# Middle node phase: the second of two rounds half a round behind the first

## What was changed

The two rounds of a pair no longer go step by step together. Round 1 runs half a round behind round 0: an engine takes a few steps of the first half of one round (divide to gates) and a few steps of the second half of the other (hidden transposes to the rows for layer 2) in turn. A half step `half(i, x, j, y)` does the first half of turn i of round x and the second half of turn j of round y. There are 15 half steps: the first has only a first half in it, the last only a second half, and the 13 between have both. The steps of a round, their tiles, the shapes and the numbers are the same. The transfers are issued round by round in the new order.

```diff
--- before.py
+++ after.py
@@ -1274,7 +1274,7 @@
             for g in range(0, NB, per):
                 yield 4 * h + g // per, g, min(per, NB - g)
 
-        PER = 20
+        PER, FIRST = 20, 10
 
         with nc.Block() as block:
             @block.gpsimd
@@ -1323,17 +1323,19 @@
                     hold(sp, sp_passed, (sem[h]["h_done"], i + 2))
                     sp.dma_start(tr[2 * i + h], eb[h][:, :, :]).then_inc(sem[h]["stored_h"], 16)
 
-                with sp.Fori(0, TURNS - 1) as i:
-                    for h in range(2):
+                def half(i, h, more):
+                    if more:
                         load(i, h)
-                    for h in range(2):
-                        store_x(i, h)
-                    for h in range(2):
-                        store_h(i, h)
-                for h in range(2):
-                    store_x(TURNS - 1, h)
-                for h in range(2):
-                    store_h(TURNS - 1, h)
+                    store_x(i, h)
+                    store_h(i, h)
+
+                half(0, 0, True)
+                with sp.Fori(0, TURNS - 2) as i:
+                    half(i, 1, True)
+                    half(i + 1, 0, True)
+                half(TURNS - 2, 1, True)
+                half(TURNS - 1, 0, False)
+                half(TURNS - 1, 1, False)
                 for h in range(2):
                     sp.wait_ge(sem[h]["stored_x"], 16 * (TURNS + 1))
                     sp.wait_ge(sem[h]["stored_h"], 16 * (TURNS + 1))
@@ -1418,35 +1420,38 @@
                     dve.sem_inc(sem[h]["h_done"], 1)
                     divide(0, h, Chain(dve, sem[h]["chain"]))
 
-                def round_pair(i, more):
-                    c = [Chain(dve, sem[h]["chain"], i, PER) for h in range(2)]
-                    for h in range(2):
-                        c[h].n = 2
-                    for h in range(2):
-                        first_sum(i, h, c[h])
-                    for h in range(2):
-                        first_norm(i, h, c[h])
-                    for h in range(2):
-                        wide(i, h, c[h], LOW, "mapped_low").then_inc(sem[h]["ff_low"], 1)
-                    for h in range(2):
-                        wide_end(i, h, c[h])
-                    for h in range(2):
-                        gate(i, h, c[h])
-                    for h in range(2):
-                        second_sum(i, h, c[h])
-                    for h in range(2):
-                        second_norm(i, h, c[h])
-                    if more:
-                        for h in range(2):
-                            divide(i + 1, h, c[h])
-                    for h in range(2):
-                        conv_rows(i, h, c[h])
-                    for h in range(2):
-                        assert c[h].n == (PER + 2 if more else PER), c[h].n
-
-                with dve.Fori(0, TURNS - 1) as i:
-                    round_pair(i, True)
-                round_pair(TURNS - 1, False)
+                def half(i, x, j, y, more=True):
+
+                    cx, cy = (Chain(dve, sem[h]["chain"], 0 if k is None else k, PER) for h, k in ((x, i), (y, j)))
+                    cx.n, cy.n = 2, FIRST
+                    if i is not None:
+                        first_sum(i, x, cx)
+                        first_norm(i, x, cx)
+                    if j is not None:
+                        second_sum(j, y, cy)
+                    if i is not None:
+                        wide(i, x, cx, LOW, "mapped_low").then_inc(sem[x]["ff_low"], 1)
+                    if j is not None:
+                        second_norm(j, y, cy)
+                    if i is not None:
+                        wide_end(i, x, cx)
+                    if j is not None:
+                        if more:
+                            divide(j + 1, y, cy)
+                        conv_rows(j, y, cy)
+                        assert cy.n == (PER + 2 if more else PER), cy.n
+                    if i is not None:
+                        gate(i, x, cx)
+                        assert cx.n == FIRST, cx.n
+
+                half(0, 0, None, 1)
+                half(0, 1, 0, 0)
+                with dve.Fori(1, TURNS - 1) as i:
+                    half(i, 0, i - 1, 1)
+                    half(i, 1, i, 0)
+                half(TURNS - 1, 0, TURNS - 2, 1)
+                half(TURNS - 1, 1, TURNS - 1, 0, more=False)
+                half(None, 0, TURNS - 1, 1, more=False)
 
             @block.scalar
             def _(act):
@@ -1490,26 +1495,32 @@
                     inverse_root(s, c, stat[h][:, 0, :], log[h][:, 0, :]).then_inc(sem[h]["rooted2"], 1)
 
                 act.wait_ge(weights, 16 * W)
-                with act.Fori(0, TURNS) as i:
-                    c = [Chain(act, sem[h]["achain"], i, 4) for h in range(2)]
-                    for h in range(2):
-                        copy_out(i, h, "turned1", "out1")
-                    for h in range(2):
-                        root(i, h, c[h])
-                    for h in range(2):
-                        copy_out(i, h, "turned2", "out2", True)
-                    for h in range(2):
-                        gates(i, h, c[h])
-                    for h in range(2):
-                        hidden_out(i, h, LOW, "turned_low", "out_low")
-                    for h in range(2):
-                        hidden_out(i, h, HIGH, "turned_high", "out3")
-                    for h in range(2):
-                        root2(i, h, c[h])
-                    for h in range(2):
-                        copy_out(i, h, "turned4", "out4")
-                    for q in c:
-                        q.close()
+                def half(i, x, j, y):
+
+                    cx, cy = (Chain(act, sem[h]["achain"], 0 if k is None else k, 4) for h, k in ((x, i), (y, j)))
+                    cy.n = 3
+                    if i is not None:
+                        copy_out(i, x, "turned1", "out1")
+                    if j is not None:
+                        hidden_out(j, y, LOW, "turned_low", "out_low")
+                        hidden_out(j, y, HIGH, "turned_high", "out3")
+                    if i is not None:
+                        root(i, x, cx)
+                        copy_out(i, x, "turned2", "out2", True)
+                    if j is not None:
+                        root2(j, y, cy)
+                        cy.close()
+                        copy_out(j, y, "turned4", "out4")
+                    if i is not None:
+                        gates(i, x, cx)
+                        assert cx.n == 3, cx.n
+
+                half(0, 0, None, 1)
+                half(0, 1, 0, 0)
+                with act.Fori(1, TURNS) as i:
+                    half(i, 0, i - 1, 1)
+                    half(i, 1, i, 0)
+                half(None, 0, TURNS - 1, 1)
 
             @block.tensor
             def _(pe):
@@ -1560,28 +1571,32 @@
 
                 pe.wait_ge(ident_ready, 1)
                 pe.wait_ge(weights, 16 * W)
-                with pe.Fori(0, TURNS) as i:
-                    for h in range(2):
-                        hold(pe, pe_passed, (sem[h]["h_done"], i + 1))
-                        turn(i, h, "ns_done", xn, "turned1")
-                    for h in range(2):
-                        two_maps(i, h, 3, FEAT, proj_s, proj_v, "out1", "projected")
-                    for h in range(2):
-                        turn(i, h, "normed", xn, "turned2")
-                    for h in range(2):
-                        wide_map(i, h, LOW, "out2", "mapped_low")
-                    for h in range(2):
-                        wide_map(i, h, HIGH, "ff_low", "mapped_high")
-                    for h in range(2):
-                        turn_hidden(i, h, LOW, "gated", "turned_low")
-                    for h in range(2):
-                        turn_hidden(i, h, HIGH, "out_low", "turned_high")
-                    for h in range(2):
-                        narrow_map(i, h)
-                    for h in range(2):
-                        turn(i, h, "xl_done", out, "turned4")
-                    for h in range(2):
-                        two_maps(i, h, 2, CONV_ROW, l1_s, l1_v, "out4", "mapped3")
+                def half(i, x, j, y):
+
+                    if i is not None:
+                        hold(pe, pe_passed, (sem[x]["h_done"], i + 1))
+                        turn(i, x, "ns_done", xn, "turned1")
+                    if j is not None:
+                        turn_hidden(j, y, LOW, "gated", "turned_low")
+                    if i is not None:
+                        two_maps(i, x, 3, FEAT, proj_s, proj_v, "out1", "projected")
+                    if j is not None:
+                        turn_hidden(j, y, HIGH, "out_low", "turned_high")
+                        narrow_map(j, y)
+                    if i is not None:
+                        turn(i, x, "normed", xn, "turned2")
+                        wide_map(i, x, LOW, "out2", "mapped_low")
```

(11 more changed lines are left out.)

## The program it belongs to

```python
ns = segment_sum(vs * a) ; nv = segment_sum(vv * a)         # sums over edges; a is divided by its own sum
ps, pv = _eq_lin(ns, nv, proj_ws, proj_bs, proj_wv)
x = node_input + _merge(ps, pv)
s2, v2 = _eq_ln(x, ln2_w0, ln2_b0, ln2_w1)
fs, fv = _eq_lin(s2, v2, f1_ws, f1_bs, f1_wv)
fs = fs * a0 ; fv = fv * a0[:, :, None]
sc = silu(fs[:, :M0])
fv = fv * sigmoid(fs[:, M0:])[:, :, None]
os_, ov = _eq_lin(sc, fv, f2_ws, f2_bs, f2_wv)
out = x + _merge(os_ * a0, ov * a0[:, :, None])
x_mid = _layernorm(node_input + out)                        # the input of layer 2
h_s = x_mid_s @ lin1_ws * a0 / sqrt(64)                     # rows that layer 2 gathers by edge
h_v = einsum('nci,cd->ndi', x_mid_v, lin1_wv) * a0 / sqrt(32)
```

## Where the time went without the edit

| what | us |
|---|---|
| median of three runs | 11012.36 (10998.35 to 11036.51) |
| the profiled execution, its time | 11035.36 |
| the profiled execution, its span | 11033.6 |
| PE busy in the span | 8536.8 (77%) |
| DVE busy in the span | 8101.6 (73%) |
| POOL busy in the span | 6405.9 (58%) |
| ACT busy in the span | 6008.1 (54%) |

### Its profile

One profiled execution on the slowest core, in us unless ns is written; L12 is line 12 of the kernel. 1 busy time (PEld: TensorE's weight loads), 2 busy tenths in 40 slices (PEclk: granted clock), 3 DMA queues, 4 the chain that ended last, 5 costly groups with the idle time before them and its releaser, 6 DMA issues. The chain is left out here.

```text
span 11033.6 us, 200234 instructions
## 1 busy us (share of the span) xinstructions
PE 8536.8 (77%) x51550; PEld 6919.0 (63%) x51550; DVE 8101.6 (73%) x20461; ACT 6008.1 (54%) x14698; POOL 6405.9 (58%) x5659
## 2 busy tenths in 40 slices
PE   5788888888888888853777676688888888888866
PEld 3566666666666666643667555566666666666656
DVE  5788787778787777777777555577777777777744
ACT  2677777777777767740000122466666666666642
POOL 0777777777777777753888200255555555555520
PEclk7999999999999999986888666799999999999988
DMA  3333333333333333333555201244444444444443
GB/s 100 93 106 105 104 106 104 106 104 105 105 106 104 105 103 104 103 99 113 173 174 171 69 27 35 87 148 150 148 147 150 149 148 149 148 148 149 148 123 103
DMA packets 1025157, 1301.85 MB, mean 118 GB/s; under 512 B 356442, under 2 KB 662016, under 8 KB 1024516
## 3 DMA queue, kind: packets, MB, share of 16 engines
q1 hardware_dynamic: 773636, 838.93, 23.8%
q0 software_dynamic: 251136, 459.61, 16.8%
HBM read 830.83 MB, written 467.10 MB: 118 GB/s over the span
## 5 line engine op out<-in xcount | busy, mean ns | idle before, releaser
L1689 POOL DMA_INDIRECT conv_src<-conv_table,conv_pair x1872 | 1921.1, 1026 | 1636.4 <-DVE conv_prod L1852 1067.3
L1780 ACT ACTIVATE conv_scaled<-conv_onehot,conv_pair 128x128 f32<-128x128 f32 x5592 | 1659.4, 387 | 1159.7 <-DVE conv_onehot L1818 1120.6
L669 POOL DMA_INDIRECT att_dstg<-dst_table,att_rec x1680 | 1802.5, 1073 | 512.2 <-issue 510.1
L669 POOL DMA_INDIRECT att_srcg<-src_table,att_rec x1680 | 1766.6, 1052 | 528.5 <-issue 502.3
L728 PE MATMUL att_banks<-att_ident,att_ch 128*128 128x128 f32 (+1 forms) x5004 | 717.7, 280 | 774.1 <-ACT att_chT L817 774.1
L728 PEld LDWEIGHTS att_banks<-att_ident,att_ch 128*128 128x128 f32 (+1 forms) x5004 | 555.8, 139 | 983.9 <-ACT att_chT L817 873.0
L1722 PE MATMUL conv_banks<-conv_w_last,conv_hid 64*128 64x224 f32 x1858 | 627.3, 419 | 568.3 <-DVE conv_prod L1852 567.0
L1735 PE MATMUL conv_banks<-conv_prod,conv_onehot 128*128 128x192 f32 x3712 | 1059.9, 369 | 0.0
L1182 PE MATMUL attend_banks<-attend_wm,attend_onehot 128*128 128x168 f32 x4160 | 751.8, 349 | 393.9 <-POOL attend_wm L1163 225.1
L741 PE MATMUL att_banks<-att_w_b,att_chT 128*128 128x224 f32 x3328 | 1016.7, 388 | 0.0
L1182 PEld LDWEIGHTS attend_banks<-attend_wm,attend_onehot 128*128 128x128 f32 x4160 | 725.2, 224 | 420.3 <-issue 237.1
(11 more groups left out here) (339 smaller groups left out, 21554.2 us busy)
## 6 DMA issues: line engine op xcount, KB each, us to landing
agg<-conv_acc SPq DMA_DIRECT2D x928, 288.0 KB, 2.3
attend_msg<-messages SPq DMA_DIRECT2D x520, 320.0 KB, 3.0
messages<-att_msg SPq DMA_DIRECT2D x416, 320.0 KB, 2.3
conv_pair<-in_conv_rec SPq DMA_DIRECT2D x944, 70.0 KB
att_es<-in_att_es SPq DMA_DIRECT2D x212, 256.0 KB
conv_src<-conv_table,conv_pair POOLq DMA_INDIRECT x1872
out_row<-agg SPq DMA_DIRECT2D x14, 2016.0 KB, 10.0
att_srcg<-src_table,att_rec POOLq DMA_INDIRECT x1680
```

The costliest lines, as they stand in the source:

```text
L669: g.indirect_dma_start(out=rows[slot][:, u, :], out_offset=None, in_=table[:, :], in_offset=bass.IndirectOffsetOnAxis(ap=rec[q][:, UNIT * ...
L1689: g.indirect_dma_start(out=src[q][:, u, 0, :], out_offset=None, in_=x_table[:, :], in_offset=bass.IndirectOffsetOnAxis(ap=ends[q][:, u // ...
L1780: last = s.activation(scaled[h][:, u, d, :], onehot[h][:, u, :], ACT.Copy, scale=geo[q][:, u // 2, u % 2, PLANE_AT[d]:PLANE_AT[d] + 1])
```

## Forecast, written ahead of the run

No engine was full in the middle node phase, so step order decides. 13 half steps of 53 us plus about 90 make 779 against 840, saving about 60 of 11012: 10955 us, range 10885 to 11015.

## Measured

The edit cost 0.82% of the run time.

The changed kernel takes 11107.96 us (median of 8 runs, 11093.06 to 11115.77) against 11015.16 us before: a ratio of 1.0082, with a 95% interval of 1.0071 to 1.0093. It is slower by about 90 us. The profiled executions have spans of 11103.3 us and 11033.6 us, 70 us apart; the one of before was among its slowest (11035.36 us against a median of 11015.16).

The account below looks back on a forecast made before the run.

Parts of the forecast that it names:

- the long waits: Middle node phase: TensorE's idle of 19 us at the long sum, 8 first norm, 7 gates gets the other round's matmuls.
- the clock's direction: Middle node phase: shorter gaps should raise the granted clock of 0.64 to 0.66 somewhat, for a half step of some 53 us.
- The prices for either clock: Middle node phase: a half step takes 64 us with the clock at its lower level throughout, some 53 with it somewhat raised.
- The other side: Middle node phase: clock at lower level throughout, phase 920 us, time about 11090; slower by over 0.3% had chance 0.08.
- The fill: Middle node phase: one added half step, 15 in place of 14; first and last together take about 90 us.

## Review

### Why the prediction was wrong

The forecast was 10955 us, faster by 0.3% or more with a chance of 0.70; the kernel measured 11108 us against 11015.

**The main cause of the measured outcome is TensorE's clock.** From 6290 to 6770 us, in the phase's middle, the granted clock fell from 0.64 to 0.56 of full speed, and TensorE's busy time rose from 337 to 403 us at the same work. That is 16 us more in the time of a pair, as much as its idle time shrank. So two half steps (each the first half of one round with the second half of the other) take 119.2 us where a pair took 119.4. The narrow maps slowed down most: one of them went from 288 to 448 ns, the larger wide map from 511 to 603 ns. The cause was shown by giving the clock back: with 45 transposes added to each half step, which nothing reads, the clock was 0.75, the two maps took 324 and 487 ns, the half step fell from 59.6 to 52.3 us and the kernel from 1.0082 to 0.9976 of the time before.

**That the long waits would go was right.** The forecast had the matmuls of the other round under VectorE's long sum, norm and gates. TensorE's waits of 19.2, 8.4 and 6.9 us in a pair are gone, and 21 us in pieces of up to 2.5 us are left. The forecast had 13 to 15 us in a half step, 26 to 30 in a pair, and so put more idle time there than came.

**The step that failed is the clock's direction.** The forecast said that shorter gaps should raise the clock somewhat and that a half step would then take 53 us. Shorter gaps came, the clock fell from 0.64 to 0.56, and a half step took 59.6 us. The kernel before had the transposes of both rounds one after the other. In the pair that was looked at, the clock rose inside a run of 28, and the first four blocks of wide maps behind it took 4.2 us; behind the 42 hidden transposes of both rounds a block of narrow maps took 0.67 us. In the new order the run of 28 is one of 14, the clock rises three transposes before its end, a wait of 2.46 us for ScalarE's copy follows, and the same wide maps take 7.2 us; a block of narrow maps takes 1.28 us. With 15 matmuls of 96 rows and 96 columns added to each half step in place of the 45 transposes, TensorE was busy for 437 of 480 us, the clock was only 0.62 and the half step 57.1 us, so how busy TensorE is doesn't decide alone. The prices for either clock were near as totals, though not in their parts: a half step at the lower level throughout was put at 64 us, with nearly 60 of TensorE's work in it, and at 0.56 it measured 59.6, with 50 us of work and 9.5 idle. One with a raised clock was put at 53, and at 0.75, with 45 transposes more in it, it measured 52.3.

**The other side was named and given too little weight.** The strongest way to a slower kernel was said to be the clock at its lower level throughout, with a phase of 920 us and 11090 us in all. The phase took 893 us. A chance of 0.08 was not what the trace of before gave: in it the clock falls while TensorE works through the maps without a gap, from 1.00 at 6412 to 6416 us to 0.80 and 0.50 in the next two windows of 4 us, and the forecast took no account of it.

**The fill was mis-sized too.** The first and last half steps, which have work of one round alone, were put at 90 us together; 893.2 us less 13 full half steps (60.3 us each, from the second first sum to the fourteenth) leaves 109. The forecast had 13 full half steps of 53 us and 779 us for the phase. Of the 114 us by which the phase exceeded that, 95 are the full half steps and 19 the first and the last. Even with the 45 transposes and the clock at 0.75, 786.3 us less 13 of 52.8 leaves 100. Since a full half step came out at half a pair in length, nothing pays for the fifteenth, and the phase grew by 45 us.

**The forecast didn't have the edge phase at all.** It took 27 us more, 0.9 us at each of the 29 turns of its loop. With 102 small memsets added to VectorE's code in the kernel before, and no other edit, the loop turn grew from 16.37 to 17.40 us; with 26 added in the changed kernel it fell from 17.27 to 16.41 us. So about 27 of the 90 us lost have nothing to do with the order of the rounds: they come from the half steps that were written out ahead of and behind the loop, which make VectorE's code longer.

The phase in the profiled executions of before isn't always as long: with only the memsets added it took 823 us at a clock of 0.68, against 848 at 0.64. That is where the 20 us between the medians and the two profiles can lie, and it wasn't looked into. The larger wide map took 430 ns there, so its 511 ns are one execution's figure; the narrow map took 288 ns in both. Left open is what about the order the clock answers to. That 45 transposes lift it more than 15 matmuls like the maps is shown, with TensorE idle no longer; but the matmuls took 50 us of the 480 and the transposes 72, so kind and amount aren't told apart. That the split of the runs of transposes is what lowered the clock is read from the two traces and wasn't tried alone.

### What to carry to other kernels

- Where an engine's clock follows its work, idle time of that engine is no reserve that a new order can simply fill. Price the new order at both levels of the clock, and look at which instructions stand where the clock rises and which where it falls, before the work is cut into smaller turns.
- A pipeline of two that is set half a round apart pays for one more half step. What it saves in each half step, times their number, must be more than that.
- Code written out ahead of a loop can move the loops of later phases. When a phase that wasn't touched changes its time, compare the interval over the turn of its loop with the others in the loop.

### What the runs showed of the hardware that was not expected

- TensorE busy for 84% of the time with maps of 64 and 96 rows and short runs of transposes was granted 0.56 of full speed; the same with 45 transposes more a half step 0.75; the edge phase, 84% busy with matmuls of 128 rows for the most part, 0.94 (7100 to 10500 us).
- Added matmuls that compute nothing made a kernel faster by about 1.1%.
- The turn of a loop costs VectorE 0.9 us more or less by where its code lies: the interval over it is 16.4 us or 17.3 to 17.4 us, and nothing between, in seven kernels.
- A mean clock raised from 0.64 to 0.76 by 144 transposes a pair did not shorten the kernel before (1.0006 of its time, 0.9991 to 1.002), as it rose mostly where the added transposes ran.
- TensorE's clock fell in the middle of maps that followed each other without a gap (a pair of wide map instructions from 0.59 to 1.01 us, 6468.82 and 6470.05 us in the kernel before).
